# New engine orders and banks in a macaron block (FFN, attention, FFN), with small activations that name ScalarE's table set

### What is the reference?

```python
x = x + 0.5 * ffn(layernorm(x))     # (8, 512, 128)
x = x + attention(layernorm(x))
x = x + 0.5 * ffn(layernorm(x))

def ffn(x):        # 16 experts of 64 hidden, the top 2 of a token count; one shared expert of 128 hidden
    s = softmax(x @ Wg.T); wk, idx = top_k(s, 2); cw = sum(one_hot(idx, 16) * wk)
    u, g = split(einsum('td,edh->teh', x, W1)); z = einsum('te,teh,ehd->td', cw, u * silu(g), W2)
    u, g = split(x @ Ws1);                      return z + (u * silu(g)) @ Ws2

def attention(x):  # 16 heads of 8; q and k rotated with a scale (xpos); causal
    q, k, v = x @ Wq.T + bq, x @ Wv.T + bv, x @ Wk.T + bk
    return softmax(mask(rotate(q) @ rotate(k).T / sqrt(128))) @ v @ Wo.T + bo
```

### What does the change do?

Two small activations on one column are added to ScalarE's list: `exp_table` behind the third attention exponential, and `silu_table` ahead of the first Silu of run 2. `max_masks` now takes one or two units and, with two, alternates their mask matmuls block by block. Calls are put in new orders on TensorE, ScalarE, VectorE and GpSimd, nearly all banks are numbered anew, explicit waits are dropped or put elsewhere, and the count of `fill` calls goes from 11 to 8. Some pairs of units whose products alternated are taken apart, others are paired with another unit: 19 pairs become 17. No arithmetic of the result changes. The diff is cut to its core:

```diff
@@ -106,7 +106,7 @@
         c["w_down"] = c["w_down"].rearrange("p (c f) -> p c f", f=D)
         up_parts = [sb(f"up_parts{i}", [P, NCH, 2, P], F32R) for i in range(2)]
 
-        table_in, table_out = sb("table_in", [P, 1]), sb("table_out", [P, 1])
+        table_in, table_out = sb("table_in", [P, 1]), sb("table_out", [P, 3])
 
 
         x_all = sb("x_all", [P, NT, D])
@@ -460,28 +460,28 @@
                     mm(two[:, s, col:col + n], stacked[h][rows, g, at * P:(at + 1) * P], stacked[kh][rows, g, HALF:HALF + n],
                        start=(step == 0), stop=False, skip_group_check=True)
 
-            def max_mask(h, g, p, i, at):
-
-                two = bank_of["max_scores", h, g, p, i]
-                diag = 2 * P * at if h == 0 else (2 + at) * P
-                for b in range(GH):
-                    for s in range(2):
-                        rows = strip(2 * p + s)
-                        last = mm(two[:, s, diag + b * ROWS:diag + (b + 1) * ROWS], mask_t[rows, b, :],
-                                  eye_bf[rows, :], start=False, stop=True, skip_group_check=True)
-                return last
-
-            def max_masks(h, g, p, i):
-                if h == 0:
-                    max_mask(h, g, p, i, 0)
-                max_mask(h, g, p, i, 1 if h == 0 else i).then_inc(s_s[p], 1)
+            def max_masks(*whose):
+
+                for block in range(HT * GH):
+                    for h, g, p, i in whose:
+                        if h and block >= GH:
+                            continue
+                        at, b = (i, block) if h else divmod(block, GH)
+                        two = bank_of["max_scores", h, g, p, i]
...
@@ -541,8 +541,7 @@
                 for step in range(2):
                     max_products(*first, step)
                     max_products(*second, step)
-                max_masks(*first)
-                max_masks(*second)
+                max_masks(first, second)
 
...
             wait(s_warm, 1)
-            keep_warm(11, bank=0)
+            keep_warm(11, bank=2)
             wait(s_xn, 1)
             features(0, bank=0)
+            keep_warm(1, bank=4)
             keep_warm(1, bank=1)
-            keep_warm(1, bank=1)
+            keep_warm(1, bank=2)
             wait(s_xf, 1)
-            logits(0, bank=1)
+            logits(0, bank=2)
+            keep_warm(1, bank=6)
             wait(s_xhi, 1)
-            gate_up(0, 0, bank=2)
-            other_up(0, 0, bank=0)
-            keep_warm(1, bank=3)
-            keep_warm(1, bank=3)
-            gate_up(0, 1, bank=3)
-            other_up(0, 1, bank=1)
-            gate_up(0, 2, bank=4)
+            gate_up(0, 0, bank=4)
+            other_up(0, 0, bank=7)
+            gate_up(0, 1, bank=1)
+            gate_up(0, 2, bank=0)
+            other_up(0, 1, bank=3)
             other_up(0, 2, bank=5)
-            gate_up(0, 3, bank=6)
-            other_up(0, 3, bank=7)
-            gate_up(0, 4, bank=2)
-            wait(s_cwp[0], 1)
-            weights_t(0, bank=3)
-            other_up(0, 4, bank=4)
-            spread_weights(0, 1, bank=3)
+            gate_up(0, 3, bank=2)
+            other_up(0, 3, bank=6)
+            weights_t(0, bank=4)
...
+            spread_weights(0, 2, bank=3)
+            other_up(0, 4, bank=7)
             ffn_down(0, 0, bank=0)
-            spread_weights(0, 2, bank=1)
-            wait(s_xn, 2)
-            features(1, bank=6)
-            spread_weights(0, 3, bank=2)
+            spread_weights(0, 3, bank=5)
+            features(1, bank=2)
             ffn_down(0, 1)
-            turned_mask(bank=1)
...
-            other_up(1, 3, bank=4)
-            other_up(1, 4, bank=2)
-            queries(0, bank=7)
-            keys_in(0, bank=4)
+            keys_in(0, bank=3)
             ffn_down(1, 1)
             ffn_down(1, 2)
             ffn_down(1, 3)
             ffn_down(1, 4)
-            select(0, banks=(4, 0, 1, 2))
-            values_in(0, bank=3)
-            wait(s_stack[0][0], 1)
+            wait(s_lo, 1)
+            select(0, banks=(6, 3, 0, 1))
+            values_in(0, bank=2)
             two_max((0, 0, 0, 0), (0, 0, 1, 0), banks=(6, 4))
-            fill(1, bank=1)
-            fill(1, bank=1)
-            fill(1, bank=1)
-            wait(s_stack[0][1], 1)
+            fill(1, bank=2)
+            fill(1, bank=0)
             two_max((0, 1, 0, 0), (0, 1, 1, 0), banks=(2, 0))
             wait(s_xn, 4)
-            features(3, bank=6)
-            fill(1, bank=7)
-            fill(1, bank=7)
-            fill(1, bank=7)
+            features(3, bank=7)
+            fill(1, bank=6)
+            fill(1, bank=6)
             queries(1, bank=7)
-            less_maximum(0, 0, bank=6)
-            keys_in(1, bank=0)
-            scores_and_max((0, 0, 0, 0), (0, 2, 1, 0), banks=(4, 2))
-            scores(0, 0, 0, 1, bank=6)
-            values_in(1, bank=1)
+            less_maximum(0, 0, bank=4)
+            keys_in(1, bank=6)
...
-            fill(1, bank=0)
-            fill(1, bank=0)
-            wait(s_kept[0], 1)
-            values(0, 0, 0, bank=0)
-            max_and_scores((0, 3, 1, 0), (0, 1, 0, 0), banks=(4, 6))
-            wait(s_lo, 2)
+            fill(1, bank=4)
+            fill(1, bank=4)
+            values_in(1, bank=3)
...
-            less_maximum(0, 2, bank=6)
-            fill(1, bank=7)
-            turn(0, 0, bank=7)
+            turn(0, 0, bank=6)
+            less_maximum(0, 2, bank=7)
             wait(s_stack[1][0], 1)
             max_scores(1, 0, 0, 0, bank=4)
-            less_maximum(0, 3, bank=0)
+            fill(1, bank=1)
             wait(s_at, 1)
-            max_and_scores((1, 0, 1, 0), (0, 2, 0, 0), banks=(2, 6))
-            wait(s_max[0], 5)
-            two_max((1, 0, 0, 1), (1, 0, 1, 1), banks=(0, 4))
-            scores(0, 2, 0, 1, bank=6)
-            fill(1, bank=2)
+            scores_and_max((0, 2, 0, 0), (1, 0, 1, 0), banks=(0, 6))
+            less_maximum(0, 3, bank=3)
+            max_scores(1, 0, 1, 1, bank=4)
+            fill(1, bank=0)
+            scores_and_max((0, 2, 0, 1), (1, 0, 0, 1), banks=(6, 0))
             values(0, 1, 0, bank=2)
-            wait(s_max[1], 6)
-            scores_and_max((0, 3, 0, 1), (1, 1, 0, 0), banks=(6, 4))
+            wait(s_p[1], 3)
+            scores_and_max((0, 3, 0, 1), (1, 1, 0, 0), banks=(4, 6))
...
-            max_and_scores((1, 1, 1, 0), (0, 3, 0, 0), banks=(6, 4))
+            scores_and_max((0, 3, 0, 0), (1, 1, 1, 0), banks=(4, 6))
             values(0, 2, 0, bank=1)
             wait(s_p[0], 4)
             scores_and_max((1, 0, 0, 0), (1, 1, 1, 1), banks=(2, 4))
             scores(1, 0, 0, 1, bank=6)
-            turn(0, 2, bank=1)
-            wait(s_kept[1], 4)
-            values(0, 3, 0, bank=0)
+            wait(s_kept[0], 4)
+            values(0, 3, 0, bank=1)
+            turn(0, 2, bank=0)
             wait(s_max[1], 8)
             max_and_scores((1, 2, 0, 0), (1, 0, 1, 1), banks=(2, 4))
-            fill(1, bank=1)
-            turn(0, 3, bank=1)
-            less_maximum(1, 1, bank=0)
-            wait(s_p[1], 6)
...
-            wait(s_p[0], 7)
-            scores_and_max((1, 1, 0, 1), (1, 3, 0, 0), banks=(2, 6))
-            scores(1, 1, 1, 1, bank=4)
-            less_maximum(1, 2, bank=0)
-            project(0, bank=1)
-            max_and_scores((1, 3, 1, 0), (1, 1, 1, 0), banks=(6, 2))
-            wait(s_xa, 1)
...
             logits(2, bank=6)
             gate_up(2, 0, bank=5)
-            gate_up(2, 1, bank=7)
+            other_up(2, 0, bank=7)
+            wait(s_kept[1], 7)
             values(1, 2, 1)
-            two_scores((1, 3, 1, 0), (1, 3, 1, 1), banks=(2, 0))
-            other_up(2, 0, bank=6)
-            gate_up(2, 2, bank=4)
-            other_up(2, 1, bank=2)
-            turn(1, 2, bank=3)
-            wait(s_cwp[2], 1)
-            weights_t(2, bank=0)
+            wait(s_p[1], 11)
+            two_scores((1, 3, 1, 0), (1, 3, 1, 1), banks=(0, 2))
+            gate_up(2, 1, bank=6)
+            turn(1, 2, bank=4)
+            other_up(2, 1, bank=3)
+            gate_up(2, 2, bank=0)
+            weights_t(2, bank=2)
             values(1, 3, 0, bank=1)
...
-            other_up(3, 2, bank=5)
-            other_up(3, 3, bank=6)
+            other_up(3, 2, bank=7)
+            gate_up(3, 4, bank=3)
+            weights_t(3, bank=4)
             ffn_down(2, 4)
-            weights_t(3, bank=4)
-            gate_up(3, 4, bank=7)
-            spread_weights(3, 1, bank=4)
-            ffn_down(3, 0, banks=(3, 0))
-            spread_weights(3, 2, bank=1)
+            spread_weights(3, 1, bank=5)
+            other_up(3, 3, bank=0)
+            other_up(3, 4, bank=6)
+            ffn_down(3, 0, banks=(1, 3))
+            spread_weights(3, 2, bank=4)
             spread_weights(3, 3, bank=2)
-            spread_weights(3, 4, bank=7)
-            other_up(3, 4, bank=4)
             ffn_down(3, 1)
...
             ffn_down(3, 4)
```

(161 more changed lines are left out.)

123 lines of the change are left out of this document (63 added, 60 removed).

### What did one profiled run look like?

How to read it: one execution, slowest core, us unless ns; L and a number is a source line. 1 busy time by engine, 2 the same in 40 slices (tenths; PEclk the granted TensorE clock), 3 DMA queues, 4 the chain that set the end, 5 groups by cost and what they waited for, 6 DMA issues and landing times.

```text
span 103.3 us, 3122 instructions; the slowest of 8 cores (102.9 to 103.3 us)
## 1 busy us (share of the span) xinstructions
PE 97.7 (95%) x1226; PEld 79.3 (77%) x1226; DVE 76.8 (74%) x206; ACT 65.4 (63%) x125; POOL 46.1 (45%) x93
## 2 busy tenths in 40 slices
PE   5969999999999999999899999999999999999990
PEld 1347998999999867757766666665886999999990
DVE  5659899927667699999999898887805472876951
ACT  5147956993752162977676968969998922696100
POOL 7405954569796021162625634335186592400000
PEclk9999999999999999999999999999999999999999
DMA  2989998100000000000000000000000000000101
GB/s 53 146 198 294 327 276 200 48 0 0 0 10 0 0 0 6 3 0 6 0 6 0 0 6 0 6 0 3 6 0 0 0 6 0 0 0 0 51 6 51
DMA packets 2702, 4.42 MB, mean 43 GB/s; under 512 B 384, under 2 KB 1536, under 8 KB 2560
## 3 DMA queue, kind: packets, MB, share of 16 engines
q1 hardware_dynamic: 2688, 4.22, 16.0%
HBM read 3.96 MB, written 0.26 MB: 41 GB/s over the span
## 4 chain that ended last, share of the span: by engine, by line
PE 72%; DVE 16%; POOL 3%; issue 3%; DMA 3%; ACT 1%; DVEq 0%; POOLq 0%
PE ps L353 25%; PE ps L384 16%; PE ps L571 8%; DVE neg_max L1412 4%; PE ps L509 4%; PE ps L344 4%; DVE neg_max L1410 3%; DMA x_all<-in_x 3%; PE ps L460 2%; DVE neg_max L1409 2%; PE ps L395 2%; PE ps L581 2%; PE ps L323 1%; PE ps L435 1%; POOL rstd L909 1%
## 5 line engine op out<-in xcount | busy, mean ns | idle before, releaser
L353 PE MATMUL ps<-xf_parts,up_parts 128*128 128x256 f32 x216 | 30.2, 289 | 0.2 <-POOL up_parts L874 0.2
L353 PEld LDWEIGHTS ps<-xf_parts,up_parts 128*128 128x128 f32 x216 | 27.0, 189 | 0.9 <-POOL up_parts L874 0.7
L384 PE MATMUL ps<-c_downs,hid 128*128 128x128 f32 x144 | 18.0, 275 | 0.0
L1412 DVE TENSOR_REDUCE neg_max<-ps 128x2 f32<-128x768 f32 (+1 forms) x16 | 16.6, 1084 | 1.1 <-PE ps L470 1.0
L384 PEld LDWEIGHTS ps<-c_downs,hid 128*128 128x128 f32 x144 | 17.1, 192 | 0.1
L884 POOL TENSOR_TENSOR hid<-product,spread 128x512 f32<-128x512 f32 x10 | 12.7, 1279 | 8.6 <-ACT spread L1065 7.0
L1099 ACT ACTIVATE probs_b<-ps 128x1024 f32<-128x1024 f32 (+1 forms) x16 | 14.0, 921 | 2.3 <-PE ps L509 2.0
L1337 DVE TENSOR_TENSOR product<-ps,act 128x512 f32<-128x512 f32 x16 | 10.8, 686 | 3.0 <-PE ps L353 2.7
L1073 ACT ACTIVATE act<-ps 128x512 f32<-128x512 f32 (+1 forms) x20 | 10.6, 561 | 1.7 <-PE ps L353 1.7
L460 PE MATMUL ps<-stacked 32*128 32x256 f32 (+1 forms) x96 | 9.4, 317 | 0.6 <-DVE neg_max L1412 0.3
L509 PE MATMUL ps<-q_less,stacked 32*128 32x256 f32 (+1 forms) x96 | 9.5, 307 | 0.2
(11 more groups left out here) (116 smaller groups left out, 174.4 us busy)
## 6 DMA issues: line engine op xcount, KB each, us to landing
c_rows<-in_rows SPq DMA_DIRECT2D x1, 1026.0 KB, 13.3
probs_b<-in_w_up SPq DMA_DIRECT2D x4, 256.0 KB, 6.0
c_late<-in_late SPq DMA_DIRECT2D x1, 512.0 KB, 10.3
c_selectors<-in_selectors SPq DMA_DIRECT2D x1, 320.0 KB, 6.9
c_downs<-in_downs SPq DMA_DIRECT2D x1, 320.0 KB, 8.0
x_all<-in_x SPq DMA_DIRECT2D x2, 128.0 KB, 4.5
c_downs<-in_downs SPq DMA_DIRECT2D x1, 256.0 KB, 8.1
probs_b<-in_w_up SPq DMA_DIRECT2D x1, 128.0 KB, 3.6
```

The costliest lines, as they stand in the source:

```text
L353: last = mm(bank[:, i * HALF:(i + 1) * HALF], up_parts[a][:, ch, side, :], xf_parts[n][:, b, :], start=(e == 0), stop=(e == len(UP_TERMS) ...
L384: last = mm(out, hid[:, k % HID_SLOTS, j * HALF + i * P:j * HALF + (i + 1) * P], c["w_down"][:, UNITS[u][j], :], start=first, stop=(u == N ...
L1412: v.tensor_reduce(out[:, i], two[:, :, 0:(3 + i) * P], AX.X, ALU.max, negate=True).then_inc(s_max[p], 1)
```

### What were the times without the change?

| | |
|---|---|
| time, median of 3 runs | 105.72 us (105.41 to 105.82) |
| profiled execution | 105.02 us, its span 103.3 us on the slowest core |
| TensorE busy | 97.7 us, 95% of the span |
| VectorE busy | 76.8 us, 74% |
| ScalarE busy | 65.4 us, 63% |
| GpSimd busy | 46.1 us, 45% |

### What happened to the run time?

The kernel now needs 1.4% more time.

The changed kernel takes 107.14 us (median of 6 runs, 106.77 to 108.8) where the kernel before takes 105.72 us (105.41 to 105.97): the ratio is 1.0137, with a 95% interval of 1.0098 to 1.0176. It is slower by about 1.4 us. The two longest of its six executions, 108.22 and 108.8 us, are those in which one or two cores had a mean granted clock of 0.991 to 0.996.

A forecast was written before the change was run, and what follows sets the result against it. TensorE was taken to bound the kernel, with VectorE's share higher in mid-attention. Terms -0.28 - 0.32 - 0.1 + 0.5 gave -0.2 us; unnamed stalls closing put it a little lower, at 105.3 us, range 104.3 to 106.3.

The forecast's parts named there:

- 0.28 us won at the start: Start: first routed weights' high part made ahead of the features' copy; GpSimd's low part, first routed gate product 0.28 us sooner.
- 0.32 us by a fill matmul less: Behind the VectorE stage: one fill matmul goes, taking 0.32 us off the chain.
- under 0.1 us by alternating masks: TensorE-bound part: alternating mask matmuls touch one call and give under 0.1 us.
- 0.5 us lost by a pair taken apart: TensorE-bound part: two units are no longer a pair, and a broken pair costs about 0.5 us.
- the small activations: ScalarE: 0.20 us each, Silu load of 1.28 us still waited for after the last exponentials, no effect on the end.
- The prediction's sum for the later part: Fill, masks and pair terms behind the start: -0.32, -0.1 and +0.5 us.
- The further 0.2 us: Whole kernel: new orders close some stalls that the rows don't name, so the likeliest time was put a little lower, 105.3 us.
- The rival that was priced: First attention half: products reach VectorE late, three gaps of 0.4 us give 106.7 us; chance of any slower time 0.27.

### Why the time rose: VectorE's list ahead of the attention

**The prediction in a few words.** It put the changed kernel at 105.3 us, range 104.3 to 106.3, most likely a little faster: 0.28 us won at the start, 0.32 us by a fill matmul less, under 0.1 us by alternating masks, 0.5 us lost by a pair taken apart, nothing by the small activations. The measured time is 107.14 us, a ratio of 1.0137 (1.0098 to 1.0176). It had most likely a faster kernel, and the measured one is slower and outside the range.

**The step that failed: which parts of the change lie on the path ahead of the attention.** The prediction counted idle time at the start and TensorE's work in the second half of the attention, and gave the reordered lists of VectorE, ScalarE and GpSimd between the start and the attention no term, which puts them at nothing without a reason. TensorE was busy without a hole there, from 9 us on, but VectorE had no slack where TensorE needs its products and the second half's features. The first residual, VectorE's addition that ends the first FFN run, moved from 22.87 to 24.35 us on the slowest core, and the second from 34.96 to 36.77 us. From there to the end the two kernels take 66.05 and 65.99 us.

The main cause is that two groups of small VectorE calls left places where they cost nothing for places where TensorE waits for what stands behind them. TensorE's waits for that, 0.5 to 0.6 and 0.4 us on all eight cores, are nearly the whole 1.0 us by which the first residual came late as the median of the eight cores (22.66 to 23.68 us).

**The main cause, 1.** `strip_identities`, two small VectorE operations, moved from the start, where that engine waited for the input anyway, to right ahead of the low part of the second half's features. There it took 1.46 us, 1.14 us of it a cast of 128x32 elements that takes 0.18 us when GpSimd is idle. (In the kernel before the cast took 1.51 us too on seven cores, beside GpSimd's memsets, but at 1.87 us, and VectorE's next work started when the input landed, at 2.97 to 3.53 us, as in the changed kernel at 3.03 to 3.57 us.) The first gate product of the second run waited 0.5 to 0.6 us for it on all eight cores. With this call alone put back that wait was gone on all eight, and the ratio fell from 1.0137 to 1.008 (1.0053 to 1.0107): 0.6 us, or 0.45 us by the median span of the cores.

**The main cause, 2.** The statistics of the second half (0.49 and 0.25 us) moved from ahead of the routing weights to behind them. Ahead they cost nothing, since the routing weights can't get on while GpSimd makes its low parts of the up weights: started 1.1 us sooner, at 10.34 in place of 11.45 us, the first of them took 2.50 in place of 1.49 us, and both ended within 0.1 us of 12.9 us. Behind them the statistics delay the normalised features, 14.78 to 16.19 us on the slowest core, and the products as well, for which TensorE then waited 0.4 us on all eight cores. This move made alone in the kernel before cost a ratio of 1.005 (1.003 to 1.0071), and there the median span rose by 0.65 us. Undone beside `strip_identities` in the changed kernel the 0.4 us wait was gone on all eight cores and the median span fell by 0.5 us, though the timed ratio, 1.0078 (1.0042 to 1.0114), does not show it. Taking TensorE's own early waits out, with the statistics left late, did not: the first residual, as the median of the eight cores, was at 23.49 us, against 23.20 us without that edit and 22.75 us with the statistics early.

Undone together the two take the median first residual from 23.68 to 22.75 us (22.66 before) and the median span from 104.4 to 103.45 us (103.1 before), 0.95 of 1.3 us. With TensorE's first banks and order, and ScalarE's copy of the second half's features, mended too, all the rest of the change left in, the ratio was 1.0032 (0.9997 to 1.0067) and the median span 103.35 us. What makes up the last 0.3 us was not separated. It is lost ahead of the first residual: that starts at 22.66 us as in the kernel before, but with three matmuls, 0.36 us, less done, and on all eight cores the second follows 12.42 to 12.45 us later, in place of 12.07 to 12.11.

**The 0.28 us at the start.** The high part of the first routed weights was made earlier as said, 6.83 in place of 7.17 us on the slowest core, and GpSimd's low part started at 7.53 in place of 7.88 us. But the high part takes 0.62 us itself and stands ahead of the copy of the features' high part, which started at 6.93 to 8.00 us on the eight cores in place of 6.38 to 6.91, latest where that block of weights landed late, so the first gate product started later, at 7.78 in place of 7.53 us on the slowest core. TensorE had 42 products behind it at 13.54 us (it is then idle for 0.49 us until 14.03), against about 13.6 us before, which is worked out from 14.35 us less six products at 0.12 us. The gain was 0.1 us, and it was spent in the next wait, since the new order asks for the routing weights at that point and they are not ready.

**Fill, masks and pairs.** The prediction's sum for the later part was +0.1 us (0.5 - 0.32 - 0.1); the traces show -0.06 us from the second residual on. With the whole first run put back to the old orders and all behind it left as changed, the ratio was 1.0036 (1.0011 to 1.0061), and TensorE waited 0.3 us on all eight cores where the two orders meet, a wait that neither kernel has: nothing behind the first run makes the loss. Each term was not measured by itself, so no more is shown than that the sum is near zero. The further 0.2 us that the prediction took off for stalls that new orders close had no row behind it; the new orders opened stalls.

**The small activations.** They were to cost 0.20 us each and bring nothing; they took 0.19 and 0.20 us, the Silu table load of 1.28 us still stands behind the last exponentials, at 78.15 us, and the number of loads stayed at eight. This held. The Trainium skill's page "ScalarE: Activation LUTs", section "What ACT_TABLE_LOAD costs", has about 1283 ns for such a load, whatever the set; the trace agrees with 1.28 us for each of the eight.

**The rival that was priced.** A slower time was to come from gaps of VectorE in the first attention half. VectorE was busy 19.94 of the 20 us from 40 to 60 us, 19.50 before; no such gaps exist, and that the time came out near the 106.7 us of this rival is chance.

### What carries over to other kernels?

- A fully busy engine does not say that the lists feeding it have slack: for each call that moves, look up what its engine did at the old place (idle, or blocked anyway) and who waits for the next call at the new one. Work that stood in idle time is free only there.
- Orders of several engines are one schedule. Three engines' old order under TensorE's new one gave 1.0131, the new ones together 1.0137; moving one call alone in the old kernel gave 1.0321, since another engine's list had a wait on it.
- A wait that is taken out may only uncover a parallel one of nearly the same length. A constant distance between two events on all cores (here 9.8 us from the routing weights to the residual) says that one chain joins them and not which engine carries it: with VectorE's list and TensorE's first order mended the distance was shorter, 8.90 to 8.93 us, and as constant. Moving one call in one list shows which.

### What did the runs show of the hardware?

A small VectorE operation can be held up for the whole length of one on GpSimd. The cast of 128x32 elements, and GpSimd's product beside it, in the changed kernel:

```profile
20.80 1.14 DVE L1374 CAST eye_bf<-eye 128x32 bf16<-128x32 f32 x1
```

```profile
20.62 1.28 POOL L872 TENSOR_TENSOR hid<-product,spread 128x512 f32<-128x512 f32 x1 [2.48 <-ACT spread L1059]
```

The cast ends at 21.94 us, right behind GpSimd's 21.90. With GpSimd idle, in the kernel with `strip_identities` put back at the start:

```profile
1.87 0.18 DVE L1374 CAST eye_bf<-eye 128x32 bf16<-128x32 f32 x1
```

A product of 128x32 with two inputs in SBUF did the same: 0.19 us in the kernel before, 1.21 us (12.02 to 13.23) beside GpSimd's subtraction of 11.89 to 13.18 us in the changed one. The Trainium skill's page "SBUF — State Buffer", section "SBUF: two separate sides", calls the port pair that VectorE and GpSimd share "an exclusive lock, not a bandwidth split"; both traces agree. The consequence for an estimate is that such an operation has two prices, 0.2 us and the rest of what GpSimd has begun, with what follows there without a gap: two routing operations took 2.50 us beside two GpSimd subtractions of 2.53 us in a row.

The granted clock of a core fell to 0.50, the 1.2 GHz level, behind a wait of TensorE of 1.5 us, and was still there through the next 2 us of full work. In that run, the kernel before with `strip_identities` moved late, it happened on three of the seven cores that waited 1.4 to 1.5 us; the other four kept 1.00. The three had spans of 106.5 to 107.1 us, the other five 105.0 to 105.6 us, so a stall of 1.5 us may cost about as much again on some cores. The Trainium skill's page "TensorE: Matmul & The Clock Gate", section "What's actually happening", has the throttled clock as the default state from which activity releases the engine; the three cores agree, which had run at 1.00 until the wait and then ran 11 or 12 matmuls in 2 us, where the others ran 20.
